# Query stage of a two-layer model: the order of SyncE's loads, and who issues the first row copies

## What was changed

SyncE issues the three small loads and the expert weights directly after the constant rows, ahead of its waits, and then the 24 copies of the first sequence. GpSimd issues all 24 copies of the second sequence, where SyncE had 8 of them and GpSimd 16. TensorE's wait for the first rows follows that.

```diff
@@ qkv, SyncE
             for hh in range(2):
                 sp.dma_start(k.RW[HROWS * hh + BROW:HROWS * hh + HROWS], dram["rows"][hh]).then_inc(s_b, 16)
-            sp.wait_ge(s_b, 32)
-            sp.wait_ge(s_p2[0], 1)
-            copy_rows(sp, k, 0, 0, range(len(PAIRS)), k.s_rows[0])
-            copy_rows(sp, k, 1, 0, range(2), k.s_rows[1])
             sp.dma_start(k.SI[:], dram["slopes"]).then_inc(s_more, 16)
             sp.dma_start(k.DL[:], dram["ramps"]).then_inc(s_more, 16)
             sp.dma_start(k.WP[:], dram["wproj"]).then_inc(s_more, 16)
             load_experts(sp, dram, k, 1)
+            sp.wait_ge(s_b, 32)
+            sp.wait_ge(s_p2[0], 1)
+            copy_rows(sp, k, 0, 0, range(len(PAIRS)), k.s_rows)
             sp.wait_ge(s_more, 48)
@@ qkv, GpSimd
-            copy_rows(pool, k, 1, 0, range(2, len(PAIRS)), k.s_rows_too)
+            copy_rows(pool, k, 1, 0, range(len(PAIRS)), k.s_rows_too)
@@ attention, TensorE, scores
-                        pe.wait_ge(k.s_rows[p1], 16 * 4 * (2 if p1 else len(PAIRS)))
-                        if p1:
-                            pe.wait_ge(k.s_rows_too, 16 * 4 * (len(PAIRS) - 2))
+                        pe.wait_ge(k.s_rows_too if p1 else k.s_rows, 16 * 4 * len(PAIRS))
```

More of the change, by code:

```diff
@@ L2063, in build @@
         k.s_out = sem("stored")
-        k.s_rows = [sem(f"first_rows{p}") for p in range(SLOTS)]
+        k.s_rows = sem("first_rows")
         k.s_rows_too = sem("first_rows_too")
```

## The computation

```python
qkv = x @ W_qkv + b_qkv
q, k, v = jnp.split(qkv, 3, axis=-1)
q = q.reshape(B, T, H, D).transpose(0, 2, 1, 3)   # B=16, T=256, H=16, D=8
...
alibi = jnp.minimum(idx[None, :] - idx[:, None], 0).astype(jnp.float32)
bias = slopes[:, None, None] * alibi
scores = jnp.einsum('bhtd,bhsd->bhts', q, k) * scale + bias[None]
w = jax.nn.softmax(scores, axis=-1)
y = jnp.einsum('bhts,bhsd->bhtd', w, v)
y = y.transpose(0, 2, 1, 3).reshape(B, T, C)
return y @ W_proj + b_proj
```

## Where the time went without the edit

| | us |
|---|---|
| median of 3 runs (lowest, highest) | 1087.91 (1086.23, 1090.69) |
| the profiled execution | 1088.8 |
| its span in the profile | 1085.9 |
| PE busy in the span | 871.3 |
| DVE busy | 720.2 |
| ACT busy | 503.7 |
| POOL busy | 478.6 |

### One profiled run, no edit

How to read it: one execution, slowest core, us unless ns; L and a number is a source line. 1 busy time by engine, 2 the same in 40 slices (tenths; PEclk the granted TensorE clock), 3 DMA queues, 4 the chain that set the end, 5 groups by cost and what they waited for, 6 DMA issues and landing times. The chain is left out here.

```text
span 1085.9 us, 25341 instructions
## 1 busy us (share of the span) xinstructions
PE 871.3 (80%) x8753; PEld 713.2 (66%) x8753; DVE 720.2 (66%) x1949; ACT 503.7 (46%) x1052; POOL 478.6 (44%) x666
## 2 busy tenths in 40 slices
PE   1779999999998689893457888888886977999930
PEld 0667888788875679893345555555553976999930
DVE  6358988989884654565576777777771176666535
ACT  0345454554541112562652666666665211666514
POOL 3102211122112237464435666676612067777763
PEclk9689999999995579997685999999999598999975
DMA  8060000000000001333345323322300012433515
GB/s 298 0 293 2 1 0 0 0 0 0 0 0 0 1 32 54 87 87 102 43 119 143 55 48 54 62 53 50 54 4 2 1 42 69 99 100 99 166 47 154
DMA packets 61913, 65.73 MB, mean 61 GB/s; under 512 B 12112, under 2 KB 53584, under 8 KB 60768
## 3 DMA queue, kind: packets, MB, share of 16 engines
q1 hardware_dynamic: 49120, 44.40, 15.4%
q0 software_dynamic: 12704, 20.11, 6.7%
HBM read 27.41 MB, written 24.03 MB: 47 GB/s over the span
## 5 line engine op out<-in xcount | busy, mean ns | idle before, releaser
L1747 DVE TENSOR_REDUCE attention_MXA<-ps 128x4 f32<-128x1024 f32 x128 | 154.9, 1222 | 54.1 <-PE ps L1901 53.7
L1814 ACT ACTIVATE XNT<-ps 128x512 f32<-128x512 f32 x256 | 140.7, 596 | 79.5 <-PE ps L1904 78.2
L1093 POOL DMA_INDIRECT by_token<-experts_ZS,experts_ID x117 | 113.5, 970 | 51.9 <-DVE experts_ZS L1227 32.7
L1087 POOL DMA_INDIRECT sorted<-experts_ZS,POS x96 | 94.0, 979 | 90.7 <-DVE POS L1165 62.0
L1365 PE MATMUL ps<-experts_XGT,experts_WC 128*128 128x128 f32 x936 | 125.2, 277 | 0.2 <-DVE experts_XGT L1214 0.2
L1578 POOL DMA_DIRECT2D ROWS<-QK x184 | 103.6, 566 | 44.6 <-POOLq L1440 18.0
L1892 PE MATMUL ps<-ROWS 50*128 50x256 bf16 x512 | 105.8, 286 | 15.2 <-PEq L1440 10.3
L1365 PEld LDWEIGHTS ps<-experts_XGT,experts_WC 128*128 128x128 f32 x936 | 115.2, 194 | 0.5 <-DVE experts_XGT L1214 0.5
L1896 PE MATMUL ps<-ROWS 53*128 53x256 bf16 x512 | 101.3, 275 | 1.6 <-DMA ROWS<-attention_MTA 0.9
L1901 PE MATMUL ps<-SI,DL 64*128 64x64 bf16 x1024 | 98.0, 196 | 0.0
L1904 PE MATMUL ps<-SI,DL 64*128 64x64 bf16 x1024 | 93.7, 190 | 0.0
(11 more groups left out here) (296 smaller groups left out, 2179.9 us busy)
## 6 DMA issues: line engine op xcount, KB each, us to landing
sorted<-Z SPq DMA_DIRECT2D x3, 2580.0 KB, 15.2
experts_XG<-sorted SPq DMA_DIRECT2D x117, 64.5 KB
ROWS<-QK SPq DMA_DIRECT2D x200, 32.0 KB
ROWS<-QK POOLq DMA_DIRECT2D x184, 32.0 KB, 2.3
W<-w SPq DMA_DIRECT2D x2, 2304.0 KB, 9.6
experts_ZS<-by_token SPq DMA_DIRECT2D x6, 512.0 KB, 5.4
WD<-wd SPq DMA_DIRECT2D x2, 1152.0 KB, 13.4
by_token<-experts_ZS,experts_ID POOLq DMA_INDIRECT x117, 2.3
```

The lines of the kernel that those rows point to most:

```text
L1087: nc.gpsimd.indirect_dma_start(out=xs[c], out_offset=bass.IndirectOffsetOnAxis(ap=k.POS[:, c, n:n + 1], axis=0), in_=ZS[c][:, n], in_offse ...
L1093: nc.gpsimd.indirect_dma_start(out=ys[c], out_offset=bass.IndirectOffsetOnAxis(ap=ID[:, g:g + 1], axis=0), in_=OG[:, g % RING, 0:D], in_of ...
L1747: nc.vector.tensor_reduce(MX[:, p].rearrange("p t (b a) -> p b t a", b=2)[:, :, :, m], ps[:, 1024 * (m % 2):1024 * (m % 2) + 1024].rearran ...
L1814: nc.scalar.activation(PR[:, h // 4 % 2, other % 4], bank(1, h), ACT.Exp, scale=BASE[other % 2]).then_inc(s_ex, 1)
```

## Forecast, written ahead of the run

The prediction took SyncE's order of copies and loads to set the query stage's end, and VectorE's end at 562.76 to set it after the change. It summed 1087.9 - 4.3 = 1083.6 us, range 1080.2 to 1087.2 us.

## Measured

The edit hardly moved the run time (-0.49%).

| | before | after |
|---|---|---|
| median of 15 runs (lowest, highest), us | 1089.35 (1086.23, 1095.11) | 1084.26 (1080.3, 1087.48) |
| profiled execution, us | 1088.8 | 1082.48 |
| its span, us | 1085.9 | 1080.7 |

The ratio after to before is 0.9951, with a 95% interval of 0.9936 to 0.9965. Of 1089.35 us that is a gain of 5.3 us, with an interval of 3.8 to 7.0 us.

What follows compares the result with a forecast made beforehand.

Steps and rivals of the forecast that it cites:

- SyncE's list of DMA issues: Query stage opening the second layer: 32 copies in 23.04 us, then five loads, the last landing at 566.84, set its end.
- The hand-over: From VectorE's end at 562.76 to TensorE's first matmul: 0.9 us, so a start at 563.7; at the least 0.4 us, 563.2.
- the copies' landing: End of the query stage: SyncE's 24 copies at 0.72 us take 17.3 us, to 557.9, landing by about 560.
- a risk, at 1.03 us each: Query stage: behind the expert weights SyncE's 24 copies would end at 565.3 and land at 567.5, the gain gone.
- this chain: Opening of the next stage: a chain of GpSimd's copies, which start with the stage; no size given.
- one shift for everything behind: After the query stage: everything shifts by the 4.0 to 4.5 us gained, since no work of the next stage is changed.
- the total of 4.3: Whole kernel: 4.3 us less than 1087.9, giving 1083.6 us, about 0.4%.

## Afterwards

### Why the prediction was right, and where two of its steps missed

**What held.** The prediction said that the query stage is ended by SyncE's list of DMA issues and not by arithmetic, and that with the loads in front and eight copies fewer VectorE would be the last. The kernel gained 5.3 us (3.8 to 7.0) where 4.3 was forecast, 1084.26 us against 1083.6. The main cause is the one named: before the change SyncE issued 32 row copies in 23.04 us, then five loads, and the next stage opened at 567.38 us although VectorE, the last to compute, was done at 562.76. With eight of the copies given to GpSimd, SyncE's list is over before VectorE, and the next stage opens 4.14 us sooner, counted from the query stage's first DMA issue (33.48 against 37.62 us). The hand-over, for which the prediction took 0.9 us from the last event of the stage to TensorE's first matmul, was 0.95 us where only the copies had been moved.

**Which half of the change did it.** The prediction let both halves shorten SyncE's list and did not weigh them against each other. The runs do: with the eight copies moved alone the kernel gained 6.1 us (interval 3.9 to 8.3); with the loads moved alone 0.8 us (-0.8 to 2.3). Ahead of the copies the expert weights slow them: SyncE's 32 took 25.50 us instead of 23.04, so that what the list saved at its end it lost in the middle.

**The first step that missed: the copies' landing.** The prediction had SyncE's 24 copies issued by 557.9 us at 0.72 us each and landed by about 560, ahead of VectorE, and so TensorE's first matmul 4.0 to 4.5 us sooner. The copies took 0.84 us each, ended at 560.62, and their rows released TensorE at 564.22, 1.7 us after the next stage had opened. From the stage's first issue TensorE started only 2.76 us sooner (35.20 against 37.96). With the expert weights taken out of the stage the same 24 copies took 17.40 us, 0.725 each, so the weights in flight are what slowed them. The prediction had this as a risk, at 1.03 us each. That rate was read from the last seven of twelve copies behind the weights; all twelve took 10.74 us, 0.90 each, which is nearer to what came. The Trainium skill states, under "DMA: Bandwidth & Descriptors", section "Issuing engines are not separate DMA queues", that DMAs started by different engines run on the same 16 DMA engines and interleave. The trace agrees: the weights went out on SyncE's queue, and GpSimd's copies on its own took a median of 8.2 us to land instead of 2.3.

**Why that miss cost nothing.** GpSimd opens attention with 24 copies of 13.3 us and only then splits the first maxima, which TensorE's later scores need. So the chain runs through GpSimd, which started with the stage. With the weights taken out, TensorE started 1.3 us sooner (33.86 against 35.20 us into the stage), and the scores behind the maxima came at the same time (52.58 against 52.53). The prediction had named this chain, but not the slack on it, which went from 2.6 to 1.2 us: by these rows a start later by more than that would have cost time.

**The second step that missed: one shift for everything behind.** The prediction let everything after the stage shift by one amount. But the expert weights had also been in the way of the next stage. Issued from 565.11 us on, they and the row copies beside them kept the DMA engines fully busy from 570 to 580 us. They had landed by 580.8, but row copies held up beside them still kept the DMA engines 0.63 busy between 582 and 584 us, where the rows of the first maxima were issued. From GpSimd's split of the maxima to the scores that need their rows it took 6.57 us before and 5.29 with the change. In the kernel before with the weights issued much later, and nothing else changed, that distance was 5.30 us. So 1.3 us came on top of 4.1, and 5.4 stood at that point of the trace. By the end of attention 0.7 of them was gone, which the prediction did not have either. That the total of 4.3 came out near the measured gain is in part luck, as the two omissions partly cancel.

**What is left open.** The 0.7 us were lost while the granted clock of TensorE differed between the two profiled executions, but no run held the clock fixed. It had been at half of full speed (1.2 GHz) since the idle end of the query stage, and it rose to 2.4 GHz 6 us after the scores behind the maxima before, and 7 to 8 us after them with the change (from 0.50 to 1.00 between 593 and 595 us, and between 588 and 590 us). By the first normalization of attention the lead of the changed kernel was down from 5.41 to 4.78 us. It grew back to 5.29 by the fourteenth of the sixteen, and fell to 4.75 at the fifteenth. In that stretch the clock was at 0.50 from 812 to 814 us with the change, and at 1.00 throughout before. The stretch from the fourteenth normalization to the fifteenth took 11.5 us in the three profiled executions in which the clock fell there, and 10.9 in the three in which it did not. So about 0.5 us of the loss goes with this second fall; what set it off no run shows, nor whether the later rise caused the earlier part.

Nor is it settled whether moving the loads as well costs anything against moving the copies alone. The ratios of 0.9951 and 0.9944 have intervals that overlap. In the profiled execution with the copies alone the last normalization came 303.83 us into the stage, against 306.07 with the whole change, though the scores behind the maxima had come within 0.2 us of each other; its clock rose at 56 us into the stage instead of 60, and did not fall again before the fifteenth normalization. One execution of each does not tell whether the order of the loads did that.

### What to carry to other kernels

A stage that ends with a barrier ends with the longest list of any engine, the issue of DMAs included: add up issues times their price (here 0.72 us for a 32 KB copy from SyncE) and compare it with the last arithmetic. Balance such lists across the engines that can issue before reordering them. A large load issued early is not free when small and urgent transfers are in flight beside it: here moving the loads alone gained 0.8 us, not clear of zero. Look at the time to landing of the small ones, also of those issued after the large load has landed, and ask which of them is on the chain and how much slack it has.

### What the runs showed of the hardware

SyncE's issue of a copy had no fixed price. The same 24 copies of 32 KB took 17.4 us with no expert weights in flight and 20.23 us with 3.4 MB of weights in flight, while GpSimd's 24 took 13.45 us beside the same weights, the 0.56 us each that it needed before. Its copies felt the load only in landing, 8.2 us instead of 2.3.

On issuing from several engines the Trainium skill says, under "DMA: Bandwidth & Descriptors", section "Issuing engines are not separate DMA queues", that it saves only the time of initiating the DMAs, "which is usually small relative to the DMA itself". Here it was not small: SyncE spent 0.72 us on each 32 KB copy, while GpSimd's copies landed in 2.3 us, and since issues follow one another, 32 of them made 23 us. The DMA engines were only 17% to 40% busy meanwhile (windows of 5 us from 540 to 560 us). With eight of the copies moved to an engine with time to spare, and nothing else changed, the next stage opened 4.5 us sooner (33.09 against 37.62 us).
